# Score stacks with their rows six partitions apart, and the constant rows of both batches first in the queue

### What does this kernel compute?

```python
q = (query @ Wq + bq).reshape(b, l2, H, DH).transpose(0, 2, 1, 3)      # H = 16, DH = 16
k = (key @ Wk + bk).reshape(b, l1 + l2, H, DH).transpose(0, 2, 1, 3)
score_prev = jnp.einsum('bhqd,bhkd->bhqk', q, k[:, :, :l1]) * SCALE
mask = jnp.arange(l1)[None, :] < seq_len1[:, None]
score_prev = jnp.where(mask[:, None, None, :], score_prev, -jnp.inf)
score = jnp.concatenate([score_prev, score_self], -1)
weights = jax.nn.softmax(score, axis=-1)
```

### Which lines change?

In the before, the copy for pair `at` fills partitions 16·at to 16·at + 15 of the stack. In the after it fills the partitions at, at + 6, at + 12, ... at + 90, in `q_stack` and `k_stack` alike, so that each partition of one still meets its partner in the other. The mask and maximum rows stay at partitions 96 to 99. The three small copies of batch 1's constant rows are issued right behind those of batch 0, ahead of all copies of parts.

```diff
                 for at, pairs in enumerate(PARTS):
                     if pairs[side] == n:
-                        eng.dma_start(stack[b][DH * at:DH * at + DH, :, :], part[b][n]).then_inc(done[b], 16)
+                        eng.dma_start(stack[b][at:MASK_ROW:len(PARTS), :, :], part[b][n]).then_inc(done[b], 16)
...
             def other_rows(b):
 
-                if b == 0:
-                    sp_eng.wait_ge(set_pool, POOL_ROWS)
                 same_rows(q_stack[b], MASK_ROW, one_row[:, :], stack_consts)
                 same_rows(k_stack[b], TOP_ROW, minus_rows[:, :], stack_consts)
                 same_rows(k_stack[b], MASK_ROW, mask_rows[b:b + 1, :], mask_stacked[b])
...
+            sp_eng.wait_ge(set_pool, POOL_ROWS)
             other_rows(0)
+            other_rows(1)
             stack_parts(sp_eng, 0, q_part, q_stack, (q_high, q_mid, q_low), q_stacked, 0)
             stack_parts(sp_eng, 0, k_part, k_stack, (k_high, k_mid, k_low), k_stacked, 1, (1, 2))
-            other_rows(1)
             stack_parts(sp_eng, 1, q_part, q_stack, (q_high, q_mid, q_low), q_stacked, 0)
             stack_parts(sp_eng, 1, k_part, k_stack, (k_high, k_mid, k_low), k_stacked, 1)
```

### What does the profiler show before the change?

How to read it: one execution, slowest core, us unless ns; L and a number is a source line. 1 busy time by engine, 2 the same in 40 slices (tenths; PEclk the granted TensorE clock), 3 DMA queues, 4 the chain that set the end, 5 groups by cost and what they waited for, 6 DMA issues and landing times.

```text
span 131.2 us, 1982 instructions; the slowest of 8 cores (128.1 to 131.2 us)
## 1 busy us (share of the span) xinstructions
PE 109.9 (84%) x696; PEld 79.9 (61%) x699; DVE 81.7 (62%) x186; ACT 52.6 (40%) x106; POOL 40.0 (30%) x57
## 2 busy tenths in 40 slices
PE   5749999990798879899789989778899999899840
PEld 2149999990286334445347555555777899799520
DVE  2197354720657998979678589226698348637762
ACT  4153437774006410867757845163713042020200
POOL 6058305100004400200001993000745754570220
PEclk9999999999757756999999999999999999999997
DMA  3993058999999991000000000000000000000102
GB/s 81 172 309 88 18 103 141 105 114 115 127 117 117 196 383 37 5 4 2 4 5 4 0 0 5 0 0 0 0 0 0 7 0 2 0 0 0 54 26 80
DMA packets 6905, 7.95 MB, mean 61 GB/s; under 512 B 1486, under 2 KB 4880, under 8 KB 6896
## 3 DMA queue, kind: packets, MB, share of 16 engines
q1 hardware_dynamic: 6688, 7.44, 31.5%
q0 software_dynamic: 208, 0.40, 2.8%
HBM read 4.03 MB, written 0.52 MB: 35 GB/s over the span
## 4 chain that ended last, share of the span: by engine, by line
PE 55%; DVE 15%; DMA 10%; issue 8%; ACT 5%; SPq 3%; POOLq 1%; POOL 1%; DVEq 0%; ACTq 0%
PE x_bank L391 7%; PE o_bank L480 6%; DMA k_stack<-minus_rows 6%; PE o_bank L373 6%; DVE row_max L940 6%; PE x_bank L373 5%; PE m_bank L447 5%; PE s_bank L467 4%; DMA x2t<-in_x2t 4%; PE m_bank L373 3%; PE o_bank L524 3%; PE m_bank L524 3%; PE s_bank L373 2%; SPq L302 2%; ACT probs L752 1%
## 5 line engine op out<-in xcount | busy, mean ns | idle before, releaser
L940 DVE TENSOR_REDUCE row_max<-m_bank 128x2 f32<-128x512 f32 x32 | 21.2, 688 | 11.5 <-PE m_bank L447 11.3
L752 ACT ACTIVATE probs<-s_bank 128x512 f32<-128x512 f32 x32 | 18.3, 597 | 16.5 <-PE s_bank L467 16.2
L447 PE MATMUL m_bank<-k_stack,q_stack 97*128 97x256 bf16 x64 | 15.1, 325 | 6.7 <-DMA k_stack<-minus_rows 3.8
L447 PEld LDWEIGHTS m_bank<-k_stack,q_stack 97*128 97x128 bf16 x64 | 5.0, 108 | 16.0 <-DVE row_max L940 9.4
L467 PE MATMUL s_bank<-q_stack,k_stack 100*128 100x256 bf16 x64 | 11.7, 273 | 0.9 <-ACT probs L752 0.7
L480 PE MATMUL o_bank<-probs,v_ones 128*32 128x256 f32 x128 | 8.6, 385 | 1.6 <-ACT probs L752 1.6
L1315 POOL TENSOR_TENSOR state_in<-far_in,mod_n 128x512 f32<-128x512 f32 (+1 forms) x4 | 4.6, 1166 | 12.0 <-DVE mod_n L1014 12.0
L467 PEld LDWEIGHTS s_bank<-q_stack,k_stack 100*128 100x128 bf16 x64 | 5.4, 99 | 4.6 <-ACT probs L752 2.9
L1324 POOL TENSOR_TENSOR qk_room<-qk_room 128x448 f32<-128x448 f32 (+2 forms) x6 | 5.9, 979 | 7.5 <-DVE qk_room L1043 7.3
L412 PE MATMUL o_bank<-warm 128*128 128x512 bf16 x15 | 5.7, 545 | 1.5 <-DVE warm L1103 1.4
L1294 POOL TENSOR_TENSOR far_in<-consts,sp 128x768 f32<-128x768 f32 x1 | 1.5, 1490 | 17.5 <-DVE sp L1147 17.5
(11 more groups left out here) (297 smaller groups left out, 288.8 us busy)
## 6 DMA issues: line engine op xcount, KB each, us to landing
q_stack<-qk_room SPq DMA_DIRECT2D x12, 128.0 KB, 6.3
k_stack<-qk_room SPq DMA_DIRECT2D x9, 128.0 KB, 9.7
x2t<-in_x2t SPq DMA_DIRECT2D x2, 256.0 KB, 5.6
xt<-in_xt SPq DMA_DIRECT2D x2, 256.0 KB, 6.1
wg<-in_wg SPq DMA_DIRECT2D x1, 512.0 KB
out<-result SPq DMA_DIRECT2D x2, 256.0 KB, 2.0
k_stack<-qk_room POOLq DMA_DIRECT2D x3, 128.0 KB, 5.8
soma_room<-in_wq SPq DMA_DIRECT2D x1, 256.0 KB, 3.0
```

Source lines behind the costliest of these rows:

```text
L447: last = mm(dst[:, T * t:T * t + T], q_stack[b][rows, slot(h), blk(t)], k_stack[b][rows, slot(h), :], start=True, stop=True)
L752: fn(probs[:, h % 8, :, :], halves(bank_of[f"a{h}", b]), ACT.Exp).then_inc(probs_ready.sem, 1)
L940: v.reduce_max(row_max[b][:, :, h], halves(bank_of[f"m{h}", b]), AX.X).then_inc(max_ready.sem, 1)
```

### What were the times without the change?

| | us |
|---|---|
| time, median of 3 runs (132.07 to 133.11) | 132.72 |
| the profiled execution, span of its slowest core | 131.2 |
| busy: PE, PEld, DVE, ACT, POOL | 109.9, 79.9, 81.7, 52.6, 40.0 |
| chain that ended last: PE, DVE, DMA, issue, ACT | 55%, 15%, 10%, 8%, 5% |
| first `max_scores` starts (core 2) | 33.46 |

### What did the forecast say?

The prediction took transfers to set the pace where the change acts, with TensorE waiting behind a backlog of copies. Idle time 3.8 plus clock 2.4 gives 6.2 us saved: 126.5 us, range 124.6 to 129.6.

### Faster or slower?

Faster: a run takes 4.4% less time than it did.

The kernel with the change takes 126.73 us (median of 4 executions, 126.14 to 127.27) against 132.52 us for the kernel before, run beside it (132.07 to 133.11). The ratio is 0.9561, 95% interval 0.9517 to 0.9605: 5.8 us or 4.4% faster. The profiled execution has a span of 124.4 us on its slowest core, core 0 (before: 131.2 us on core 2).

A forecast was written before the change was run, and what follows sets the result against it.

The forecast's parts named there:

- the two terms of the sum, 3.8 and 2.4 us: Savings around the first maximum product: 3.8 us of TensorE idle time, 2.4 us behind it through the clock; together 6.2 us.
- the second term: After the first maximum product: the clock stays near 1.00 without the idle time, taken as 2.4 us saved.
- The copies keep up with their issue, at 218 GB/s or more.: Stack copies over 91 partitions keep pace with the queue, so everything lands before TensorE's projections end at 29.7 us.
- The idle time comes back: 3.8 us.: Before TensorE's first maximum product: with no backlog to wait for, the whole idle 3.8 us is returned.
- Without the idle time the clock stays near 1.00, worth 2.4 us.: Behind the first maximum: split product about 1.35 us instead of 2.93, 1.6 us saved; 2.4 us taken in all.
- a bound of 4.0 us: From 33 to 52 us: VectorE's busy 5.75 and 9.24 of 19 us let at most 4.0 us be saved.
- If the copies are no faster, the constants alone give 1 us, 131.7.: Case at the stack copies: only the constants' own wait goes, about 1 us, and the time is 131.7 us.
- A step of six might make each copy slower, 134.1 us.: Strongest contrary case: each stack copy takes 1.25 us instead of 1.10, TensorE starts 1.4 us later, time 134.1 us.

### Why was the prediction right, and where its terms were off?

The main cause is the rate of the copies inside SBUF that build the score stacks. With sixteen rows in a row they moved 108 to 119 GB/s, at best 1.10 us for one, while the queue issued one every 0.6 us. The backlog held up the first maximum product until 31.5 to 33.5 us, with TensorE idle 3.8 us on the slowest core. With the rows six partitions apart they move about 206 to 229 GB/s, land in 2.5 us instead of 8.5, and the product follows the projections without a gap. Spreading alone gave 127.0 us against 132.24, almost all of the 5.8 us; moving the constants alone gave 131.49 against 132.24. And with fast copies but the start held back to 30.8 to 33.5 us by another wait, the kernel took 132.94 us against 132.02: the gain passes through that start, with the shorter stage behind it.

Point by point:

- The forecast was 126.5 us, 6.2 us less than before; measured were 126.73, 5.8 us less. The direction and the main mechanism held, and the two terms of the sum, 3.8 and 2.4 us, came out near what the slowest cores show. The clock behind the second term did not come as said, and that term's size was in part luck.
- **The copies keep up with their issue, at 218 GB/s or more.** They kept up, at a little less: 229 GB/s with the last loads among them, 206 GB/s where copies run alone, which is the pace of the issue (six copies of 128 KB issued in 3.87 us). The prediction had no row for this step. Layouts with a step of one, two, three and six partitions show what the spreading avoids. With at most four rows of a copy on one port the median landing took 8.5 us, with three 4.5, with two 2.6 and 2.5, whatever stretch was covered. The Trainium skill, "SBUF — State Buffer", section "Door 1: The DMA port swizzle", says which partitions share one of 16 DMA ports: four neighbours and, within each half of 64 partitions, the four that lie 32 on. It gives about 109 GB/s for partitions 0 to 15, which reach four ports; the trace agrees for sixteen rows in a row (108 to 119 GB/s). An estimate from the same page's 27.2 GB/s per port, for three rows on the fullest port, is 145 GB/s; at a step of three only half of the copies have three there, the others two (218 GB/s), which makes 174 GB/s over all, and 181 to 211 were measured.
- **The idle time comes back: 3.8 us.** Right as a mechanism and near as a size. Between the slowest cores of the two profiles the start of the maxima moved by 4.3 us, from 33.5 to 29.2. With the spreading alone, and with steps of two and three, the slowest core started at 29.6 to 29.9 us, 3.6 to 3.9 earlier. The wait had been read on one core only, and another had waited 6.4 us for the same copies. Now TensorE's rate in the projections sets the start, and the cores spread from 25.2 to 29.2 us. Those with more idle time to win are not the slowest, so the metric keeps the smaller figure.
- **Without the idle time the clock stays near 1.00, worth 2.4 us.** The clock did not stay there. It was 1.00 from 29.5 to 33.4 us, but 0.81 from 33 to 42 us and 0.61 from 36.6 to 39.5, behind a second wait of TensorE, 1.6 us until 37.5 us, for VectorE's small steps. The product of 12 matmuls took 1.67 us instead of 2.93 (forecast about 1.35), 1.3 us saved instead of 1.6. The stage from the first maximum to the first scores still became 2.4 us shorter between the slowest cores (18.4 to 16.0). The 2.4 had been chosen below a bound of 4.0 us and not worked out, so that it agrees is in part luck. On the cores that start early the stage took up to 17.0 us, and the medians of the eight cores differ by only 1.0 (18.0 to 17.0). That VectorE bounds this stage held: it is busy 14.31 of its 15.89 us on the slowest core. What the clock alone is worth was not settled. With filling matmuls in the old wait the stage was 1.1 us shorter in the median, yet that kernel took 133.02 us against 132.24.
- **If the copies are no faster, the constants alone give 1 us, 131.7.** With the constants moved alone it was 0.8 us, 131.49. In the whole change their place can't be told apart from nothing: 0.9561 with it and 0.9613 without, with overlapping intervals.
- **A step of six might make each copy slower, 134.1 us.** That did not happen; the median landing of the `k_stack` copies fell on every core, from between 7.6 and 9.6 us to 2.4 or 2.5.

### What carries over to other kernels?

When a copy inside SBUF writes few partitions, look at which ones: 16 neighbouring rows ran at half the rate of 16 rows with a step of two or six, and where the partition order is only a private agreement between two operands of a matmul, changing it cost nothing that was measured here. Compare the rate at which a queue issues with the rate at which it moves data; if the second is lower, the last small transfer behind it is named by the trace as the cause, but moving it away shows the next one. And read a wait on all cores, not on the slowest of one profile: behind it may lie a cause, here TensorE's early rate, that decides how much of the gain each core keeps, and it changes from one execution to the next.

### What did the runs show of the hardware that was not expected?

TensorE's rate in the first 20 us differs from core to core in the same execution. From 12 to 16 us core 0 of the kernel after does 20 matmuls at a granted clock of 0.50, and core 7 does 37 at 1.00; their first maxima start 4.0 us apart. The runs do not show why. The granted clock as recorded does not always tell this rate: on core 2 of the kernel before it reads 1.00 from 12 to 20 us, with 20 matmuls in each 4 us.

Filling matmuls put into the old wait kept the granted clock up through the next stage, and no time was won. With 16 of them it was 0.93 to 1.00 from 33 to 42 us on the eight cores, instead of 0.51 to 0.88. From 42 to 52 us it was back at 0.66 to 0.68 on three cores and 0.87 to 0.89 on the other five.

The busy share of the DMA engines did not tell how fast the copies were: it was 1.18 at 119 GB/s with sixteen rows in a row and 0.78 at 206 GB/s with the rows six partitions apart.
